# Routing weights applied to the experts' output rows on VectorE, down outputs in three PSUM banks

**Profile.** One profiled execution on the slowest core, in us unless ns is written; L12 is line 12 of the kernel. 1 busy time (PEld: TensorE's weight loads), 2 busy tenths in 40 slices (PEclk: granted clock), 3 DMA queues, 4 the chain that ended last, 5 costly groups with the idle time before them and its releaser, 6 DMA issues.

```text
span 1172.6 us, 18665 instructions
## 1 busy us (share of the span) xinstructions
PE 1052.3 (90%) x6624; PEld 628.7 (54%) x6624; DVE 828.4 (71%) x2036; ACT 582.5 (50%) x905; POOL 374.2 (32%) x696
## 2 busy tenths in 40 slices
PE   1488999999998999999998999989999899999997
PEld 1365343367875434337886533336888543333786
DVE  6668888555677888835766888855577788883565
ACT  4453665644353566573335266565335446657242
POOL 6144322132542331223434332212254233112342
PEclk9999999999999999999999999999999999999999
DMA  6266000000119100000024600000011910000002
GB/s 180 84 74 63 2 3 1 19 19 1 55 57 122 13 2 2 2 19 19 18 91 63 74 2 2 2 19 19 1 55 55 116 22 2 2 1 20 19 19 72
DMA packets 49919, 41.30 MB, mean 35 GB/s; under 512 B 9824, under 2 KB 49312, under 8 KB 49824
## 3 DMA queue, kind: packets, MB, share of 16 engines
q1 hardware_dynamic: 49824, 40.08, 19.1%
HBM read 19.74 MB, written 4.19 MB: 20 GB/s over the span
## 4 chain that ended last, share of the span: by engine, by line
PE 63%; DVE 20%; issue 6%; ACT 5%; SPq 3%; DMA 2%; POOL 1%; DVEq 0%; ACTq 0%
PE ps_main L1304 18%; PE ps_acc L1304 11%; PE ps_spare L1366 9%; PE ps_acc L1572 9%; PE ps_main L1546 6%; DVE mxa L1081 5%; DVE ps_spare L1078 4%; PE ps_spare L1304 3%; ACT pexp L910 3%; DMA qs<-qkT 2%; DVE sgf L1124 2%; PE ps_spare L1388 1%; SPq L584 1%; PE ps_spare L1606 1%; PE ps_spare L1370 1%
## 5 line engine op out<-in xcount | busy, mean ns | idle before, releaser
L910 ACT ACTIVATE pexp<-ps_main 128x1024 f32<-128x1024 f32 (+3 forms) x384 | 293.2, 809 | 172.9 <-PE ps_main L1546 170.6
L1366 PE MATMUL ps_spare<-ks,qs 96*128 96x512 bf16 (+3 forms) x768 | 228.4, 331 | 36.4 <-DVE mxa L1081 11.7
L1081 DVE TENSOR_REDUCE mxa<-ps_spare 128x1 f32<-128x512 f32 (+2 forms) x304 | 199.7, 686 | 53.2 <-PE ps_spare L1366 27.0
L756 POOL TENSOR_SCALAR_AFFINE_SELECT pexp<-pexp 128x256 f32<-128x256 f32 x256 | 102.5, 408 | 355.7 <-ACT pexp L910 353.6
L1366 PEld LDWEIGHTS ps_spare<-ks,qs 96*128 96x128 bf16 x768 | 71.8, 97 | 224.4 <-DVE mxa L1081 79.2
L1546 PE MATMUL ps_main<-qs,ks 99*128 99x512 bf16 (+3 forms) x768 | 175.4, 327 | 5.0 <-ACT pexp L910 4.6
L1078 DVE CUSTOM_DVE_ANT_0 ps_spare<-ps_spare,causal 128x384 f32<-128x384 f32 (+1 forms) x256 | 157.4, 639 | 19.6 <-PE ps_spare L1366 16.9
L1572 PE MATMUL ps_acc<-pexp,vt 128*32 128x512 f32 (+3 forms) x1536 | 163.3, 498 | 0.9 <-POOL pexp L756 0.7
L764 POOL TENSOR_TENSOR gu_lo<-sgm,gu_hi 128x512 fp32r<-128x512 f32 x64 | 82.8, 1294 | 201.1 <-ACT gu_hi L929 201.1
L929 ACT ACTIVATE gu_hi<-sgm 128x512 fp32r<-128x512 f32 x64 | 40.4, 632 | 167.1 <-DVE sgm L1285 167.1
L1546 PEld LDWEIGHTS ps_main<-qs,ks 99*128 99x128 bf16 x768 | 65.6, 98 | 69.9 <-ACT pexp L910 33.7
(11 more groups left out here) (220 smaller groups left out, 2139.8 us busy)
## 6 DMA issues: line engine op xcount, KB each, us to landing
xr<-in_L_attn_x_dram SPq DMA_DIRECT2D x100, 128.0 KB, 2.2
qs<-qkT SPq DMA_DIRECT2D x96, 128.0 KB, 7.9
out_dram<-x SPq DMA_DIRECT2D x16, 256.0 KB, 2.3
ks<-qkT SPq DMA_DIRECT2D x48, 64.0 KB, 6.4
stage_w<-in_L_attn_w_dram SPq DMA_DIRECT2D x4, 512.0 KB, 4.8
stage_w<-in_L_attn_w_dram SPq DMA_DIRECT2D x1, 1024.0 KB, 5.8
stage_w<-in_L_ffn_gate_w_dram SPq DMA_DIRECT2D x1, 704.0 KB, 6.4
stage_w<-in_L_ffn_up_w_dram SPq DMA_DIRECT2D x1, 704.0 KB, 7.8
```

Source lines behind the costliest of these rows:

```text
L756: nc.gpsimd.affine_select(out=v, in_=v, compare_op=ALU.is_ge, fill=0.0, base=0, pattern=[[0, 2], [1, P]], channel_multiplier=-1)\
L910: nc.scalar.activation(pexp[:, n % 4, :, 0:w], ps_main[:, 2 * pr:2 * pr + 2, 0:w], ACT.Exp, scale=SCALE).then_inc(exp_done.sem, 1)
L1081: last = nc.vector.reduce_max(dst, ps_spare[:, bank_of(s), 0:nj * kn].rearrange("p (j n) -> p j n", j=nj), AX_X)
L1366: ins = nc.tensor.matmul(o, qs[0:SROWS, c, g * GH + j, (qt - c * CT) * P:(qt - c * CT + 1) * P], ks[0:SROWS, g, k0:k0 + kn], start=True, s ...
```

**Timings so far.**

- median of 3 runs: 1172.2 us (1171.87 to 1173.69)
- profiled execution, its own time: 1174.3 us
- its span: 1172.6 us
- TensorE matmul busy: 1052.3 us (90%)
- TensorE weight load busy (overlaps): 628.7 us (54%)
- VectorE busy: 828.4 us (71%)
- ScalarE busy: 582.5 us (50%)
- GpSimd busy: 374.2 us (32%)
- mean granted TensorE clock: 0.996 of full speed

**Task.**

```python
xn = _layernorm(x)
h = rmsnorm(xn)                       # attention: q, k, v, rope, causal softmax
x1 = xn + ao @ w_o
x_flat = rmsnorm(x1)
scores = softmax(x_flat @ gate_w)
top_scores, top_idx = top_k(scores, 2)
top_scores = top_scores / sum(top_scores)
g = silu(einsum('td,edi->tei', x_flat, w1))
u = einsum('td,edi->tei', x_flat, w3)
expert_outs = einsum('tei,eid->ted', g * u, w2)
moe_out = sum(expert_outs[tok, top_idx] * top_scores[..., None], axis=1)
s = x1 + moe_out
ffn = (silu((xn @ gate_w.T) * gate_s) * ((xn @ up_w.T) * up_s)) @ down_w.T * down_s
out = x + s * silu(ffn)
```

**Modification.** The broadcast product, the split of the routing weights and their transposes are gone. The weights stay in `shares`, one value per token (partition) and expert. The down product of an expert now starts a sum of its own in each of two banks' worth of output, u = 0 and 1; these halves go round three banks, the two of `ps_acc` and bank 0 of `ps_spare`. VectorE takes each half out with two `scalar_tensor_tensor` (output row times weight plus `x1`, 128x256), two steps after gate and up of that expert. TensorE waits for the addition that frees a bank before it writes there. The once-per-chunk addition and the exchanged order at the change of chunks are gone too. `mrow`, which lay in the dropped `cT`, has a tile of its own, and the setup on GpSimd drops the fills of `cT` and `pick`.

```diff
-    (3, 1, 6): [("route", 0, 3)], (3, 1, 7): [("ct", 0), ("ct_out", 0)],
+    (3, 1, 6): [("route", 0, 3)],
...
-    (7, "b"): [("route", 1, 3)], (8, "a"): [("ct", 1), ("ct_out", 1)],
-    (8, "b"): [("stats", 0)], (9, "b"): [("add", 0), ("norm", 0)], (10, "b"): [("stats", 1), ("xt", 0)],
+    (7, "b"): [("route", 1, 3)],     (8, "b"): [("stats", 0)], (9, "b"): [("norm", 0)], (10, "b"): [("stats", 1), ("xt", 0)],
...
+        def down_bank(n, u):
+            i = (2 * n + u) % 3
+            return ps_acc[:, i, :] if i < 2 else ps_spare[:, 0, :]
...
-                    act.wait_ge(mh_done.sem, mh_done.at(b, n + 1))
+                    act.wait_ge(mu_used.sem, mu_used.at(b, n + 1))
...
-                        link(nc.vector.tensor_tensor(rt[:, 7], rt[:, 2], rt[:, 6], ALU.add))
-                        if c:
-                            dve.wait_ge(ct_ps.sem, ct_ps.at(b, c))
-                        link(nc.vector.tensor_copy(cpart[:, :, 0, :], rt[:, 7]))
-                        link(nc.vector.tensor_tensor(rt[:, 0], rt[:, 7], cpart[:, :, 0, :], ALU.subtract))
-                        link(nc.vector.tensor_copy(cpart[:, :, 1, :], rt[:, 0]))
-                        nc.vector.tensor_tensor(cpart[:, :, 2, :], rt[:, 0], cpart[:, :, 1, :], ALU.subtract)\
-                            .then_inc(cp_done.sem, 1)
-
-                def add_moe(c):
-
-                    dve.wait_ge(md_ps.sem, md_ps.at(b, (c + 1) * NE))
-                    for u in range(2):
-                        i = c * CT + 2 * u
-                        v = x1[:, i:i + 2, :].rearrange("p t d -> p (t d)")
-                        last = nc.vector.tensor_tensor(v, v, ps_acc[:, u, :], ALU.add)
-                    last.then_inc(moe_added.sem, 1)
+                        nc.vector.tensor_tensor(shares[:, c], rt[:, 2], rt[:, 6], ALU.add).then_inc(shares_done.sem, 1)
+
+                def add_expert(n, u):
+
+                    c, e = divmod(n, NE)
+                    if e == 0:
+                        dve.wait_ge(shares_done.sem, shares_done.at(b, c + 1))
+                        dve.wait_ge(x1_done.sem, x1_done.at(b, 2 * c + u + 1))
+                    else:
+                        dve.wait_ge(y_added[u].sem, y_added[u].at(b, n))
+                    dve.wait_ge(md_ps.sem, md_ps.at(b, 2 * n + u + 1))
+                    for t in range(2):
+                        i = c * CT + 2 * u + t
+                        last = nc.vector.scalar_tensor_tensor(out=x1[:, i, :], in0=down_bank(n, u)[:, t * D:(t + 1) * D],
+                                                              scalar=shares[:, c, 2 * u + t, e:e + 1], in1=x1[:, i, :],
+                                                              op0=ALU.mult, op1=ALU.add)
+                    last.then_inc(y_added[u].sem, 1)
...
-                    dve.wait_ge(mu_used.sem, mu_used.at(b, n + 1))
-                    dve.wait_ge(wb_ps.sem, wb_ps.at(b, n + 1))
-                    nc.vector.tensor_tensor(sgm[:, s, :], ps_spare[:, 0, :], sgm[:, s, :], ALU.mult)\
-                        .then_inc(mh_done.sem, 1)
+                    if n >= 2:
+                        add_expert(n - 2, 0)
+                        add_expert(n - 2, 1)
                     dve_side(BESIDE_EXPERTS.get((n, "b"), []))
-                add_moe(CHUNKS - 1)
+                for n in (N_EX - 2, N_EX - 1):
+                    add_expert(n, 0)
+                    add_expert(n, 1)
...
+                        if b:
+                            pe.wait_ge(y_added[1].sem, y_added[1].at(b, -1))
...
-                        elif kind == "ct":
-                            c, = at
-                            pe.wait_ge(cp_done.sem, cp_done.at(b, c + 1))
-                            o = side("ct", c)[0:3 * NE, :].bitcast(BF16)
-                            for t in range(CT):
-                                ins = nc.tensor.transpose(o[:, t * P:(t + 1) * P],
-                                                          cpart[:, t, :, :].rearrange("p a e -> p (a e)"), identb[:, :])
-                            ins.then_inc(ct_ps.sem, 1)
...
-                def weights(n):
-                    c, e = divmod(n, NE)
-                    if e == 0:
-                        pe.wait_ge(ct_done.sem, ct_done.at(b, c + 1))
-                    if n:
-                        pe.wait_ge(mh_done.sem, mh_done.at(b, n))
-                    nc.tensor.matmul(ps_spare[:, 0, :], pick[:, e, :], cT[:, c, :], start=True, stop=True)\
-                        .then_inc(wb_ps.sem, 1)
-
                 def down2(n):
                     c, e = divmod(n, NE)
                     pe.wait_ge(mlo_done.sem, mlo_done.at(b, n + 1))
-                    if n == 0:
-                        pe.wait_ge(ot_done.sem, ot_done.at(b, N_HALF))
-                    elif e == 0:
-                        pe.wait_ge(moe_added.sem, moe_added.at(b, c))
-                    for t in range(CT):
-                        ins = three(ps_acc[:, t // 2, t % 2 * D:(t % 2 + 1) * D], gu, wd2,
-                                    lambda a, k: a[:, n % 3, t * P:(t + 1) * P], lambda a, k: a[:, e, :], [0],
-                                    first=(e == 0 and t % 2 == 0), last=(e == NE - 1))
-                    ins.then_inc(md_ps.sem, 1)
+                    for u in range(2):
+                        if n == 0:
+                            pe.wait_ge(ot_done.sem, ot_done.at(b, N_HALF))
+                        elif n == 1 and u == 0:
+                            pe.wait_ge(shares_done.sem, shares_done.at(b, 1))
+                        elif u:
+                            pe.wait_ge(y_added[0].sem, y_added[0].at(b, n))
+                        else:
+                            pe.wait_ge(y_added[1].sem, y_added[1].at(b, n - 1))
+                        for t in range(2):
+                            i = 2 * u + t
+                            ins = three(down_bank(n, u)[:, t * D:(t + 1) * D], gu, wd2,
+                                        lambda a, k: a[:, n % 3, i * P:(i + 1) * P], lambda a, k: a[:, e, :], [0],
+                                        first=(t == 0))
+                        ins.then_inc(md_ps.sem, 1)
                 for n in range(N_EX):
-                    if n != NE + 1:
-                        gate(n)
-                    if n != NE:
-                        pe_side(BESIDE_EXPERTS.get((n, "a"), []))
+                    gate(n)
+                    pe_side(BESIDE_EXPERTS.get((n, "a"), []))
                     up(n)
-                    if n != NE:
-                        weights(n)
                     if n >= 2:
                         down2(n - 2)
-                    if n == NE:
-                        pe_side(BESIDE_EXPERTS.get((n, "a"), []))
-                        gate(n + 1)
-                        weights(n)
                     pe_side(BESIDE_EXPERTS.get((n, "b"), []))
```

More of the change, by code:

```diff
@@ L241, in build @@
         causal = sb("causal", [P, CH], BF16)
-        pick = sb("pick", [P, NE, P], BF16)
         cos_t = sb("cos_t", [P, TILES, HD], F32)
@@ L268, in build @@
         rs = sb("rs", [P, 10, CT], F32)
-        cpart = sb("cpart", [P, CT, 3, NE], BF16)
-        cT = sb("cT", [P, CHUNKS, CH], BF16)
-        mrow = cT[0:GH * MROWS, :, :]
+        shares = sb("shares", [P, CHUNKS, CT, NE], F32)
+        mrow = sb("mrow", [GH * MROWS, 2, CH], BF16)
         def shared(*stages):
@@ L385, in build @@
         e_done = count("e_done", CHUNKS)
-        cp_done = count("cp_done", CHUNKS)
-        ct_ps = count("ct_ps", CHUNKS)
-        ct_done = count("ct_done", CHUNKS)
+        shares_done = count("shares_done", CHUNKS)
         N_EX = CHUNKS * NE
@@ L391, in build @@
         mu_ps = count("mu_ps", N_EX)
-        wb_ps = count("wb_ps", N_EX)
         msil_done = count("msil_done", N_EX)
         mu_used = count("mu_used", N_EX)
-        mh_done = count("mh_done", N_EX)
         mhi_done = count("mhi_done", N_EX)
         mlo_done = count("mlo_done", N_EX)
-        md_ps = count("md_ps", N_EX)
-        moe_added = count("moe_added", CHUNKS, 1)
+        md_ps = count("md_ps", 2 * N_EX)
+        y_added = [count(f"y_added{u}", N_EX) for u in range(2)]
         fin_done = count("fin_done", 2 * CHUNKS, 1)
@@ L470, in side @@
                 return ps_spare[:, 1, :]
-            if kind in ("lt", "ct"):
+            if kind == "lt":
                 return ps_spare[:, 0, :]
@@ L627, in link @@
                 pool.wait_ge(pchain0, n[0])
-            nc.gpsimd.memset(half_neg[:, :], -0.5).then_inc(moe_added.sem, 1)
+            nc.gpsimd.memset(half_neg[:, :], -0.5)
             link(nc.gpsimd.memset(ident[:, :], 0.0))
@@ L649, in _ @@
                 factors(-1, c, link)
+            nc.gpsimd.memset(vt[:, :, :, :], 1.0).then_inc(gmul_done.sem, 1)
             nc.gpsimd.memset(identb[:, :], 0.0).then_inc(out_sem.sem, 1)
             nc.gpsimd.memset(causal[:, :], 0.0).then_inc(fin_done.sem, 1)
-            nc.gpsimd.memset(vt[:, :, :, :], 1.0).then_inc(gmul_done.sem, 1)
```

(29 more changed lines are left out.)

**Predicted.** TensorE was taken to bound the expert stage, with VectorE behind it. Gains of 7.1 us an item and half a microsecond at the end, 28.5 in all, less 4 charged: 1172.2 - 28.5 + 4 = 1148 us, range 1141 to 1159.

**Effect.** Run time went down by 1.8%.

The changed kernel takes 1151.6 us (median of four runs, 1150.4 to 1152.3) against 1172.5 us for the kernel before on the same chip: a ratio of 0.9819, 95% interval 0.9802 to 0.9836, or 20.9 us less. The forecast was 1148 us, 1141 to 1159. The profiled execution took 1151.72 us, its span is 1150.0 us (1172.6 before).

The account below looks back on a forecast made before the run.

Parts of the forecast that it names:

- broadcast products: Expert stage, TensorE, between up and down: 16 products of 0.23 us leave the chain, less one in shadow, 3.5 us an item.
- The transposes: TensorE: two sets of transposes of the split routing weights leave the chain, 2 x 0.34 = 0.7 us per batch item.
- the wait for attention's low half: Early in the expert stage: this wait has the second multiplication in it and gets 0.7 us shorter an item.
- the wait for the routing: First chunk, before the next value matmuls: of TensorE's 3.07 us about 2.6 goes, 2.2 an item beyond the transposes already counted.
- The price on VectorE: Expert stage: about 1 us more VectorE work per expert, at its limit around the chunk change; charged 1 us an item, 4 in all.
- no bank is waited for: Three output banks: new waits charged nothing, since each addition has the next expert's gate and up, 2.8 us, to finish.
- four-part set of multiply-adds: VectorE, each expert: four multiply-adds of 128x256, about 0.41 us each = 1.65, in place of one multiplication of 0.69.
- The way to the other side: Expert stage: VectorE's additions hold the banks, 0.8 us TensorE waiting per expert, 51 us back, about 1195 us; chance of slower 0.05.

**Why the prediction was right, and where it was not.**

**The main cause.** TensorE sets the pace of the expert stage, and 16 broadcast products an item were taken out of its queue, each worth 0.23 us there. With one unread product of the same shape put back for each expert, and VectorE left as it was, the changed kernel took 1163.9 us instead of 1151.5: 12.5 of the 21.3 us between that kernel and the one before (1172.8) are this. The prediction had 3.5 us an item, 14 us in all, for 15 products that stood on the chain. The trace with the products back is 3.2 us an item longer; 0.2 us of the difference is a wait of transposes for VectorE that the products hide (0.66 us on the chain without them, 0.44 with them). Right in kind and nearly in size.

**The transposes and the wait for attention's low half.** The prediction took 0.34 us for each chunk's transposes and 0.7 us for the shorter wait. In the expert stage the second chunk's transposes are gone with their 0.34 us, and the wait fell from 1.32 to 0.82 us, so 0.5. With 15 products x 0.23 = 3.5 these make 4.3 us an item, of which 0.2 goes back for that wait for VectorE. The expert stage of an item went from 84.2 to 79.9 us, 4.3 less, so 0.2 us is left unexplained. The first chunk's transposes belong to the next point.

**The step that failed: the wait for the routing.** Ahead of an item's expert stage the prediction had TensorE held for 3.07 us by the split and the transposes of the first chunk's routing weights, with 2.6 us of them to be won. It had taken an exponential that ends at 1078.05 us on the chain for the last one. It was not: the chain turns off there to the routing and shows only what came last. The timeline of the kernel before has the rest:

```profile
1077.93 0.21 ACT L889 ACTIVATE rs<-rs 128x4 f32<-128x4 f32 x1
...
1078.57 1.88 ACT L910 ACTIVATE pexp<-ps_main 128x512 f32<-128x512 f32 x4 [0.43 <-PE ps_main L1546]
...
1079.23 1.81 POOL L756 TENSOR_SCALAR_AFFINE_SELECT pexp<-pexp 128x256 f32<-128x256 f32 x4 [0.71 <-ACT pexp L910]
...
1080.45 0.27 DVE L1172 TENSOR_TENSOR cpart<-rt,cpart 128x32 bf16<-128x32 f32 x1
1080.78 0.34 PE L1451 MATMUL ps_spare<-identb,cpart 128*24 128x128 bf16 x3 [0.79 <-DVE cpart L1172]
```

Four more exponentials end at 1080.45 and their masks at 1081.04, and the last value matmuls need these. The routing, which ended at 1080.72, hid behind them. The first chunk gave 0.35 us an item (2.30 to 1.95 us from the last scores to the first gate product) and not 2.6, 9 us less in all than the sum had. In the kernel before with the transposes alone moved behind the first gate product, the kernel took 1173.7 us against 1172.8: ahead of the first gate product 0.3 us an item were won, and the transposes took 0.5 where they now lay. The 9 us were not there.

**The price on VectorE.** The prediction charged 1 us an item for stretches in which VectorE would reach its limit. It did get to 9.3 busy of 10 us at the change of chunks, but TensorE stayed at 10.00 there. On the chain of the whole stage one set of transposes waits for VectorE (0.66 us instead of 0.44), which is 0.2 us an item, about 1 us in all instead of 4. That no bank is waited for was right: the banks' additions appear nowhere among TensorE's waits in the expert stage. A four-part set of multiply-adds ran in 1.66 us, as estimated, though one alone is shown with 0.48.

**The way to the other side.** It was put as VectorE holding the banks, at 1195 us. The changed kernel did not go that way, but it is near: with one more addition of 0.97 us an expert it took 1175.7 us, slower than the kernel before.

**What the sum did not have.** With the tiles `pick` and `cT`, which fed the broadcast, five GpSimd fills left the setup, and VectorE's work beside them got faster. With five such fills put back (two memsets and three selects) the kernel took 1153.3 us instead of 1151.5, so 1.8 us of the gain are theirs. The prediction did not look at the setup at all.

So that the total came near, 24.5 us less forecast and 20.9 measured, was in part luck, for errors cancelled: 9 us too much for the routing wait and 1 us too much for the low half, against 3 us too much charged for VectorE, some 2 us of gain in the setup that were not counted, and about 1 us of the expert stages that stays unexplained. Of the 4.0 us by which the first projection came earlier in the first two traces (44.5 to 40.6 us), only about 2 are shown to be the fills' doing; from one execution to another it started anywhere from 42.7 to 44.5 us with the fills, and from 40.6 to 41.2 without.

**What to carry to other kernels.**

Before a wait on the chain is counted as a gain, look in the timeline for what would end next: the chain shows the last releaser, and here a second one ended 0.3 us after the first. Work taken from the engine that sets the pace is worth its pipelined step (0.23 us), not its shown duration (0.39 us). And that an engine off the chain takes work over at almost no cost, as here, does not mean that it can take more: with one more addition an expert, ahead of work that TensorE needs, 24 of 50 us showed, though in the changed kernel VectorE was busy only 59.6 of an expert stage's 79.9 us.

**What the runs showed of the hardware.**

In the setup VectorE and GpSimd hold each other up on SBUF. A 128x1536 subtraction of VectorE's with two SBUF inputs took 2.64 us beside a select of GpSimd's and 1.75 without. From the timeline of the kernel before (start us, us), and then the durations of its selects and of the four parts of a norm (ns, shortest, median and longest, then first and last start in us):

```profile
24.81 2.16 DVE L978 TENSOR_TENSOR fup_lo<-stage_w,fup_hi 128x1536 fp32r<-128x1536 f32 x1 [0.68 <-ACT fup_hi L786]
26.89 2.64 DVE L978 TENSOR_TENSOR fdown_lo<-stage_w,fdown_hi 128x1536 fp32r<-128x1536 f32 x1
```

```profile
L661 POOL TENSOR_SCALAR_AFFINE_SELECT pick<-pick x3: 1087/1091/2416, 23.0 to 25.5; 128x1024 bf16<-128x1024 bf16 x3
L953 DVE TENSOR_SCALAR xn<-gsil,rstd,nmr x4: 404/1113/1834, 16.5 to 19.6; 128x256 f32<-128x256 f32 x4
```

The second subtraction began at 26.89 us, about 1.0 us before the last select ended at 27.92, and is 0.9 us longer, as if it had stood still for nearly all of that time. The other way round too: that select began at 25.50 us, while the first subtraction was running, and took 2.42 us where the two selects before it took 1.09. The Trainium skill, "SBUF — State Buffer", section "Who interferes with whom", says that a VectorE instruction with two SBUF inputs contends with a GpSimd instruction that reads SBUF, and that the port pair they share is an exclusive lock; the trace agrees, with 0.9 us longer for 1.0 us of overlap.

Memsets do it to the norm (128x256 tiles, one SBUF tensor as input). Its first part took 0.40 us; the other three took 1.83, 1.11 and 1.11, and each ended about 0.15 us after a memset beside it, 4.22 us for the four. But the moment counts, and not only the number of memsets: in the kernel before with the transposes moved, whose setup is the same, the four took 2.37 us, and in the changed kernel, with three memsets left beside them, 2.52.

The 64 added 128x512 additions, also with two SBUF inputs, show it within one trace: the 48 that ran beside a low half of GpSimd's (which reads two SBUF tiles) took 0.92 to 1.58 us, and the 16 others 0.68 to 0.69. The multiply-adds of the changed kernel, with one input in PSUM and one in SBUF, took 0.47 to 0.49 us, all 256 of them, also where a low half ran beside them.
